# Pairs of batches in a Winograd product: running sums in one bank, LoRA sums moved to phases five and six, GpSimd sums moved to VectorE

### Which function is being tuned?

```python
def cond(x, weight, bias, lora_a_weights, lora_b_weights, scaling_factors, adapter_id):
    base = jnp.einsum('bsi,oi->bso', x, weight) + bias
    a_sel, b_sel = lora_a_weights[adapter_id], lora_b_weights[adapter_id]
    scale = scaling_factors[adapter_id]
    low = jnp.einsum('bsi,bri->bsr', x, a_sel)
    delta = jnp.einsum('bsr,bor->bso', low, b_sel)
    return base + scale[:, None, None] * delta

def ffn(x, codes, absmax, bias):
    w = (NF4[codes.reshape(-1)].reshape(-1, 64) * absmax[:, None]).reshape(codes.shape)
    return jnp.einsum('bsd,od->bso', x, w) + bias

# x: (8, 512, 2048) f32; both weights 2048 x 2048; 8 adapters of rank 16
out = x + ffn(cond(x, weight, bias, lora_a, lora_b, scaling, adapter_id), codes, absmax, ffn_bias)
```

### What was edited?

Apply runs in 28 rounds of two batches: the 14 products of a round go through the seven weight blocks in the order B11, T1, T2, B22, T3, B21, T4, first for one batch and then for the other. P1, P6 (T2), P7 (T3) and P4 (T4) accumulate one after the other in one bank of the batch (`bank_x`), P5 and P3 in `bank_d`, P2 in `bank_y`; VectorE adds the bank's running value to the block in SBUF after the product at which that block needs it, so that the sums U2 and U3 are no longer made apart. The seven operands of x are a ring of seven tiles over the products. The LoRA products go to a pair of banks of their own (`bank_z`) in phases five and six, eight images of two blocks in a round: half are added by VectorE to the blocks in SBUF, the other half (`ext`) to blocks of phase seven's addends, which are loaded from DRAM, added to and stored again through three buffers (`temp`). Phase seven has no LoRA products. The rows of g are split into high and low once, in the first stage, and stored as the image that is loaded later (`gi_d`), instead of being split at each load. GpSimd keeps its DMA issues and the setting of pads; its sums are VectorE's or are gone. Loads and stores of blocks are of 128 x 512 instead of 128 x 1024.

```diff
...
-    HOMES = [[0, 1, 2, 3, 5, 4, 6, 7]]
+    B11, T1, T2, B22, T3, B21, T4 = range(7)
...
+    HOMES = [[0, 2, 3, 4, 1, 5, 6, 7]]
...
-        b11, t3, t1, t2, b21, b22, t4, spare = HOMES[-1]
-        HOMES.append([b11, spare, t1, t2, b21, t3, b22, t4])
+        b11, t1, t2, b22, t3, b21, t4, spare = HOMES[-1]
+        HOMES.append([spare, t2, b22, t1, b11, t3, b21, t4])
...
+    NR = NT // 2
+    RX = 7
+    LOW_AT = (B11, T2, T3, B21)
+    Z_FIRST, Z_ROUNDS = FINAL // 2, 2 * NR
+    Z_SLOTS = [(2, 1, 0, 0), (4, 0, 0, 0), (5, 1, 0, 1), (7, 0, 1, 0), (9, 1, 1, 0), (10, 0, 0, 1), (12, 1, 1, 1),
+               (13, 0, 1, 1)]
+    IMAGES = Z_ROUNDS * len(Z_SLOTS)
+    TEMPS = 3
...
-    HI_LEAD, LO_LEAD = 5, 4
+    SUM_LEAD, HI_LEAD, LO_LEAD = RX - 1, RX - 2, RX - 3
...
+    def images_at(n):
+        q, i = divmod(n, RP)
+        found = []
+        for slot, (when, ext, b, d) in enumerate(Z_SLOTS):
+            r = q - Z_FIRST - when // RP
+            if when % RP == i and 0 <= r < Z_ROUNDS:
+                found.append((len(Z_SLOTS) * r + slot, 2 * (Z_FIRST + r) + b, ext, d))
+        return found
...
         acc, tr_x, tr_q, misc, g_ps = ps[0:2], ps[2:4], ps[4:6], ps[6], ps[7]
-        bank_a, bank_b, bank_c, bank_d = ps[0:2], ps[2:4], ps[4:6], ps[6:8]
+        bank_z, bank_x, bank_d, bank_y = ps[0:2], ps[2:4], ps[4:6], ps[6:8]
...
             def store_g(j):
-                sp.wait_ge(s_gsb, j + 1)
-                sp.dma_start(g_d.rearrange("r (u t e) -> r u t e", t=NS, e=P)[:, :, j, :],
-                             g_sb[:, :].rearrange("r (u e) -> r u e", e=P)).then_inc(s_gst, 16)
+                for half, src, done, firsts in ((HI, g_hi, s_ghi, (0, 2 * R)), (LO, g_lo, s_glo, (R,))):
+                    sp.wait_ge(done, j + 1)
+                    for first in firsts:
+                        for t in range(NB):
+                            dst = gi_d[t, first:first + R, :].rearrange("r (u j e) -> r u j e", j=NS, e=P)[:, :, j, :]
+                            sp.dma_start(dst, src[t * R:(t + 1) * R, :].bitcast(F32).rearrange("r (u e) -> r u e", e=P)
+                                         ).then_inc(s_gst, 16)
...
+            def load_temp(e):
+                it, r, d = ext_block(e)
+                ph, t = divmod(it, NT)
+                if e >= TEMPS:
+                    sp.wait_ge(s_tst[e % TEMPS], 16 * (e // TEMPS))
+                elif e == 0:
+                    sp.wait_ge(s_bst, 32)
+                sp.dma_start(temp[e % TEMPS][:, :], acc_d[Q12 if ph == FINAL // NT else U3, t, r, d]
+                             ).then_inc(s_tld[e % TEMPS], 16)
+
+            def store_temp(e):
+                it, r, d = ext_block(e)
+                ph, t = divmod(it, NT)
+                sp.wait_ge(s_ze, e + 1)
+                sp.dma_start(acc_d[Q12 if ph == FINAL // NT else V1, t, r, d], temp[e % TEMPS][:, :]
+                             ).then_inc(s_tst[e % TEMPS], 16)
...
         @block.gpsimd
         def _(pool):
...
-            def add_u(it):
-                ph = it // NT
-                u = u_sb[it % 2][:, :].unsqueeze(1).to_broadcast([P, 2, QW])
-                pool.wait_ge(s_u2, it + 1)
-                for r in range(2):
-                    pool.wait_ge(s_add[it % 2][r], 16 * adds_before(it))
-                mid = o_sb[it % 2][:, :, :, :].rearrange("p r d o -> p (r d) o")[:, 1:3, :]
-                tt(mid, mid, u, ALU.add).then_inc(s_pu, 1)
-                if ph == NF - 1:
-                    for r in range(2):
-                        pool.wait_ge(s_ext[it % 2][r], 16 * ((it - LAST) // 2 + 1))
-                    mid = e_sb[it % 2][:, :, :, :].rearrange("p r d o -> p (r d) o")[:, 1:3, :]
-                    tt(mid, mid, u, ALU.add).then_inc(s_pu, 1)
-
-            def add_u3(it):
-                ph = it // NT
-                o22, y = o_sb[it % 2][:, 1, 1, :], u3_sb[:, :]
-                pool.wait_ge(s_u3, it + 1)
-                pool.wait_ge(s_p5, it + 1)
-                if ph == 0:
-                    if it >= 2:
-                        pool.wait_ge(s_out[it % 2][1], 16 * (it // 2))
-                    tt(o22, y, p5_sb[:, :], ALU.add).then_inc(s_p22, 1)
-                    return
-                tt(y, y, p5_sb[:, :], ALU.add).then_inc(s_y, 1)
-                pool.wait_ge(s_y, it - NT + 1)
-                if ph == NF - 1:
-                    e22 = e_sb[it % 2][:, 1, 1, :]
-                    tt(e22, e22, y, ALU.add)
-                tt(o22, o22, y, ALU.add).then_inc(s_p22, 1)
-
             pool.wait_ge(s_xst, 16 * UNITS)
             nc.gpsimd.memset(a_st[:, :, 0:8:2, :, :].bitcast(F32), 0.0).then_inc(s_zero, 1)
-            w_t3(0, slice(0, HH - 1))
-            a_difference(0)
...
+            for i in range(2):
+                ins = nc.gpsimd.memset(g_b[i][:, :].bitcast(F32), 0.0)
+            ins.then_inc(s_zero, 1)
 
...
+            def first_sum(it, pos, r, d, bank, done):
+                b, o = it % 2, o_sb[it % 2][:, r, d, :]
+                dve.wait_ge(s_prod, number(it, pos) + 1)
+                if it >= NT:
+                    dve.wait_ge(s_block[b][r][d], loaded(it))
+                    tt(o, bank[b][:, :], o, ALU.add).then_inc(done, 1)
+                else:
+                    if it >= 2:
+                        dve.wait_ge(s_block[b][r][d], stored(it - 2))
+                    nc.vector.tensor_copy(o, bank[b][:, :]).then_inc(done, 1)
+
+            def next_sum(it, pos, r, d, bank, before, done):
+                o = o_sb[it % 2][:, r, d, :]
+                dve.wait_ge(s_prod, number(it, pos) + 1)
+                dve.wait_ge(before, it + 1)
+                tt(o, bank[it % 2][:, :], o, ALU.add).then_inc(done, 1)
...
+            def second_next(it, pos, r, d, bank, before, done):
+                if it < LAST:
+                    return
+                e = e_sb[it % 2][:, r, d, :]
+                dve.wait_ge(s_prod, number(it, pos) + 1)
+                dve.wait_ge(before, it - LAST + 1)
+                tt(e, bank[it % 2][:, :], e, ALU.add).then_inc(done, 1)
+
+            def add_p1(it):
+                first_sum(it, B11, 0, 0, bank_x, s_y11)
+                second_first(it, B11, 0, 0, bank_x, s_f11)
...
+            def add_u2(it):
+                first_sum(it, T2, 0, 1, bank_x, s_y12)
+                second_first(it, T2, 0, 1, bank_x, s_f12)
+
+            def block12(it):
+                next_sum(it, B22, 0, 1, bank_d, s_y12, s_o12)
+                second_next(it, B22, 0, 1, bank_d, s_f12, s_e12)
+
+            def block22(it):
+                next_sum(it, T3, 1, 1, bank_x, s_y22, s_o22)
+                second_next(it, T3, 1, 1, bank_x, s_f22, s_e22)
+
+            def block11(it):
+                next_sum(it, B21, 0, 0, bank_y, s_y11, s_o11)
+                second_next(it, B21, 0, 0, bank_y, s_f11, s_e11)
+
+            def block21(it):
+                first_sum(it, T4, 1, 0, bank_x, s_o21)
+                second_first(it, T4, 1, 0, bank_x, s_e21)
...
-            def block22(it):
-                dve.wait_ge(s_l22, it - FINAL + 1)
-                dve.wait_ge(s_p22, it + 1)
-                out_block(it, 1, 1, bank_b, s_o22)
-
-            def second11(it):
-                dve.wait_ge(s_diff, 4 * (it - LAST) + 1)
-                second_block(it, 0, 0, bank_a, s_o11)
-
...
+            def add_lora(image, it, ext, d):
+                dve.wait_ge(s_z, image + 1)
+                for r in range(2):
+                    if ext:
+                        e = ext_number(image, r)
+                        dve.wait_ge(s_tld[e % TEMPS], 16 * (e // TEMPS + 1))
+                        target, done = temp[e % TEMPS][:, :], s_ze
+                    else:
+                        target, done = o_sb[it % 2][:, r, d, :], s_zo
+                        if (r, d) == (1, 0):
+                            dve.wait_ge(s_block[it % 2][r][d], loaded(it))
+                        else:
+                            dve.wait_ge({(0, 0): s_y11, (0, 1): s_o12, (1, 1): s_o22}[r, d], it + 1)
+                    tt(target, bank_z[r][:, :], target, ALU.add).then_inc(done, 1)
...
             for n in range(PRODUCTS):
-                it, pos = divmod(n, NF)
-                ph, t = divmod(it, NT)
-                if pos == 0 and it:
+                q, i = divmod(n, RP)
+                ph, qq = divmod(q, NR)
+                it = 2 * q
+                if i == 0 and q:
                     block21(it - 1)
-                    if it > LAST:
-                        second11(it - 1)
-                        second22(it - 1)
-                if pos == 1 and it > LAST:
-                    second12(it - 1)
-                if pos == 2 and it > LAST:
-                    second21(it - 1)
-                if pos == 4:
-                    make_u(it)
-                if it + 1 < ITERS and pos in (T3 + 1, T1 + 1, T2 + 1, B22 + 1):
-                    x_block_sum(it + 1, pos - 1)
-                if pos == 5 and ph:
-                    block11(it)
```

(218 more changed lines are left out.)

924 lines of the change are left out of this document (465 added, 459 removed).

### What did one profiled run look like?

The page is one execution under the profiler, slowest core; times in us unless marked ns, Lnnn a source line. Parts: engine busy times, 40 slices in busy tenths (PEclk is TensorE's granted clock), DMA queues, the critical chain, the costliest instruction groups (busy, mean ns, idle before and its releaser), DMA issues.

```text
span 2324.2 us, 26660 instructions
## 1 busy us (share of the span) xinstructions
PE 2109.5 (91%) x9552; PEld 1712.9 (74%) x9552; DVE 1728.1 (74%) x2267; ACT 894.3 (38%) x1379; POOL 482.1 (21%) x272
## 2 busy tenths in 40 slices
PE   4899999999999998999799799799989969967887
PEld 3777788787787876788688688678768858845665
DVE  8888789869874646656867966976787797776665
ACT  7644555545553223323322322422333343332221
POOL 4100000000000002101323522442422232233333
PEclk7999999999999999999999899999989989978888
DMA  9688799989888987334353454435435635544444
GB/s 262 225 233 239 229 259 262 251 250 269 252 249 251 243 247 212 108 120 158 111 181 140 147 178 155 160 130 183 165 135 187 213 107 173 173 177 152 161 165 158
DMA packets 328442, 445.74 MB, mean 192 GB/s; under 512 B 19144, under 2 KB 220040, under 8 KB 325112
## 3 DMA queue, kind: packets, MB, share of 16 engines
q1 hardware_dynamic: 325000, 433.01, 59.6%
q0 software_dynamic: 3312, 11.03, 1.5%
HBM read 284.58 MB, written 160.45 MB: 191 GB/s over the span
## 4 chain that ended last, share of the span: by engine, by line
PE 59%; issue 17%; DVE 11%; DMA 6%; POOL 6%; ACT 1%; SPq 0%; POOLq 0%; DVEq 0%; ACTq 0%
PE ps L1577 18%; PE ps L1579 18%; PE ps L1578 18%; DVE wb L1269 3%; PE ps L1620 2%; PE ps L1592 2%; DMA xc_d<-rq 2%; DMA rq<-xc_d 2%; DVE xs L1304 1%; POOL u_sb L786 1%; POOL o_sb L791 1%; POOL e_sb L774 1%; ACT wq_nat_w L847 1%; POOL o_sb L769 1%; DMA code_w<-in_L_ffn_codes_dram 1%
## 5 line engine op out<-in xcount | busy, mean ns | idle before, releaser
L1577 PE MATMUL ps<-wb,xs 128*128 128x512 f32 x1568 | 638.5, 407 | 78.2 <-DVE wb L1269 49.8
L1578 PE MATMUL ps<-wb,xs 128*128 128x512 f32 x1568 | 631.7, 403 | 0.0
L1579 PE MATMUL ps<-wb,xs 128*128 128x512 f32 x1568 | 629.5, 401 | 0.0
L1577 PE MATMUL ps<-wq,tile 128*128 128x512 f32 x1088 | 469.7, 432 | 11.1 <-DVE tile L1163 11.1
L1579 PE MATMUL ps<-wq,tile 128*128 128x512 f32 x1088 | 428.6, 394 | 0.0
L1578 PE MATMUL ps<-wq,tile 128*128 128x512 f32 x1088 | 427.2, 393 | 0.0
L1577 PEld LDWEIGHTS ps<-wb,xs 128*128 128x128 f32 x1568 | 307.9, 196 | 148.0 <-DVE wb L1269 54.6
L1579 PEld LDWEIGHTS ps<-wb,xs 128*128 128x128 f32 x1568 | 306.7, 196 | 67.5
L1578 PEld LDWEIGHTS ps<-wb,xs 128*128 128x128 f32 x1568 | 308.3, 197 | 59.6
L925 ACT CAST xs<-xr 128x512 fp32r<-128x512 f32 x224 | 136.5, 622 | 482.5 <-DVE xr L1287 235.1
L1577 PEld LDWEIGHTS ps<-wq,tile 128*128 128x128 f32 x1088 | 206.0, 189 | 80.2 <-issue 14.1
(11 more groups left out here) (124 smaller groups left out, 2695.0 us busy)
## 6 DMA issues: line engine op xcount, KB each, us to landing
raw<-in_L_cond_weight_dram SPq DMA_DIRECT2D x128, 512.0 KB, 5.7
x_raw<-xc_d SPq DMA_DIRECT2D x112, 512.0 KB, 4.2
o_sb<-acc_d SPq DMA_DIRECT2D x96, 512.0 KB, 5.2
xc_d<-rq SPq DMA_DIRECT2D x26, 1792.0 KB, 8.0
acc_d<-o_sb SPq DMA_DIRECT2D x64, 512.0 KB, 4.1
wc_d<-cs SPq DMA_DIRECT2D x62, 448.0 KB, 6.7
x_nat<-in_x_dram SPq DMA_DIRECT2D x104, 256.0 KB, 4.6
wr<-wc_d SPq DMA_DIRECT2D x24, 1024.0 KB, 6.7
```

The lines of the kernel that those rows point to most:

```text
L1577: nc.tensor.matmul(out_ap, t_hi, m_hi, start=first, stop=False, skip_group_check=onto)
L1578: nc.tensor.matmul(out_ap, t_hi, m_lo, start=False, stop=False, skip_group_check=onto)
L1579: return nc.tensor.matmul(out_ap, t_lo, m_hi, start=False, stop=last, skip_group_check=onto)
```

### How fast was the old version?

| what | value |
|---|---|
| median of 3 runs | 2325.09 us (2321.11 to 2329.95) |
| profiled execution, its own time | 2326.04 us |
| its span in the trace | 2324.2 us |
| granted TensorE clock, mean over the span | 0.955 |
| TensorE matmul busy | 2109.5 us (91%), 9552 instructions |
| VectorE busy | 1728.1 us (74%), 2267 instructions |
| ScalarE busy | 894.3 us (38%), 1379 instructions |
| GpSimd busy | 482.1 us (21%), 272 instructions |
| mean DMA rate | 192 GB/s |

### What happened to the run time?

Faster: a run takes 3.7% less time than it did.

The changed kernel took 2238.63 us, median of 4 runs (2235.31 to 2247.45), against 2326.11 us before: a ratio of 0.963, 95% interval 0.960 to 0.967, or 87 us less. Its profiled execution took 2235.92 us, with a span of 2233.8 us.

What follows compares the result with a forecast made beforehand. TensorE was taken to bound the kernel, losing time to waits on VectorE's sums. Phase seven minus 64 us, phases five and six minus 40, the first four minus 25 and stores plus 5 made minus 124: 2200 us, range 2145 to 2285.

Steps and rivals of the forecast that it cites:

- four terms of the sum: Phase seven minus 64 us, phases five and six minus 40, phases one to four minus 25, first-stage stores of g plus 5.
- the contention: GpSimd's sums: beside them one VectorE subtraction of 512 elements takes 2.31 us where another sum that size takes 0.69.
- the step of one product's slack for every sum: In apply, each sum gets one product of the other batch as slack; fewer waits give phases one to four about 25 us.
- the step that failed: Phases five and six give back about 40 us, gaining least because VectorE is nearly full there.
- the forecast's own strongest way to the other side: Phases five and six: TensorE waits at LoRA pairs for VectorE's bank emptying and stored blocks; ends near 2350 us; slower 0.10.

### Why the prediction held in its total and missed in its parts

The forecast was 2200 us in a range of 2145 to 2285, faster with a chance of 0.85, and the kernel took 2238.63 us. The direction and the range held, the range in part by luck. Of the four terms of the sum, which made minus 124 us, one had the wrong sign, one was nearly seven times too small and two were little more than half of what was measured. In the traces two terms came out 65 us better than forecast together and two 99 us worse, which left a gain of some 90.

The main cause of the gain is phase seven, forecast to fall by 64 us, which fell by 112.5 (274.3 to 161.8 us). Its iterations had been some 31 us long where TensorE's products alone need 19.0. Two things lengthened them. The LoRA work: with all of it left out of phase seven of the kernel before, the phase took 211.7 us, 62.6 less; with the second LoRA products alone left out it took 31.1 less. And GpSimd's sums: cut to one column they gave 37.4 us with the LoRA work in place, and 28.8 more where it was out. The two meet in one wait: TensorE stood idle for 22.2 us ahead of LoRA products whose banks VectorE had still to read, and either edit ends that wait. With both out phase seven took 182.9 us at 19.0 us an iteration. So 91.4 of the 112.5 us are these two. The remaining 21.1 us lie in the first iteration of the phase: it took 42.6 us there against 19.4 us in the changed kernel, with TensorE waiting for split weights. Some 10 of them may be moved and not saved, as the last iteration of phase six is that much longer in the changed kernel (32.5 against 22.9 us).

What TensorE did with the 112.5 us is read from the traces, with a matmul's time taken from its start to the next start, less the idle time. Its waits fell by 57.8 us (60.4 to 2.6), the products themselves by 25.9 at the higher clock (0.99 granted against 0.85), the LoRA matmuls and those that lay out their low stack by 24.7, and the tail behind the last product by 4.1. Of the 24.7, 17.3 us are LoRA products, and these came back in phases five and six.

The forecast had the LoRA work and the contention among its reasons, so the mechanism was right and the size was off, in both of its ends: it took 239 us for the phase from a window that began 35 us inside it (274.3 us), behind most of the long first iteration (52.8 us), and it put the phase after the change at 175 us, 13 more than the 161.8 measured.

GpSimd's sums beside the changed phase seven, as many and as wide as before but on scratch tiles, cost 9.1 us only. VectorE's low split of a loaded x tile rose from a mean of 0.68 to 1.12 us, and VectorE had slack for part of it; but the sums also cost VectorE less there, 14 us of busy time where they had cost it 36.5 before. How much of the 37.4 us is longer VectorE operations and how much is VectorE's wait for GpSimd's results was not separated. The Trainium skill, "SBUF — State Buffer", section "SBUF: two separate sides", says that VectorE and GpSimd share one pair of ports under an exclusive lock, which a VectorE operation with two SBUF inputs takes against a GpSimd operation that reads SBUF. The traces agree: beside GpSimd's sums operations with two SBUF inputs took up to 2.9 us in phase seven and up to 5.1 at a boundary between phases, beside a sum of 128 x 2048, and those that read a PSUM bank stayed at 0.68 to 0.69.

Phases one to four were forecast at minus 25 us for fewer waits and gave 41.7. Fewer waits it was, but not by the step of one product's slack for every sum: inside a phase, from the third iteration to the seventh, one took 21.0 to 21.4 us before and 20.6 and 21.8 in turn after. The gain lies at the boundaries between phases. The first iteration of phases two to four took 33.2 to 36.1 us before and 22.4 after; the waits that the profile lists for these three phases fell from 40.4 to 14.2 us. Of the 40.4, 18.0 were for split weights, and these are gone; for 22.4 the profile names no releaser. Giving the sums of the weights T3 and T4 back to GpSimd cost 16.3 us in phases one to four together, so the engine is the smaller part. That the later place of T3 in the order is the larger part was argued from this and not tried by itself.

Phases five and six were forecast at minus 40 us, a term for which the forecast gave no row, and rose by 30.6 (372.8 to 403.4 us): the step that failed. It went wrong in two places. The forecast had said that the number of LoRA products stays as it is. That is so in the kernel, but not in these phases: they had 64 and have 128, which took 17.2 us more of TensorE's time (15.2 to 32.4), and the forecast charged only VectorE for them. And the waits did not fall. VectorE, reckoned nearly full there, is busy for 154.5 of 202 us in phase five; but TensorE's waits rose from 30.9 us, for split weights and the low stack, to 42.5 us, all ahead of the LoRA products, most of them for VectorE to empty the one pair of LoRA banks. This was the mechanism of the forecast's own strongest way to the other side, at a third of the price that it had put there (2 us for each of 64 images). The last 2 us of the rise are products at a slightly slower pace.

Two parts of this wait were measured: taking VectorE's LoRA sums off the stored blocks' loads gave back 11 us, and putting the LoRA sums ahead of one block sum that waits for a product gave back 10. Whether the two add up was not tried; some 31 us of these waits would be left even then. What makes the first and the last two iterations of each phase the longest (26 to 32.5 us, the others 21.4 to 25.8) is open: VectorE's order around the weight splits at the boundary is a suspicion, not shown.

The first stage was forecast at plus 5 us for more and smaller stores of g and cost 33. In each of its four quarters 24 issues hold SyncE's queue (16.0 to 18.6 us), VectorE waits for the last to land (6.8 to 15.6 us), and the products come some 10 us late, four times. With the same bytes in 3 issues a quarter, apply started 40 us earlier and the kernel took 2198.6 us, a ratio to the kernel before of 0.948 (0.945 to 0.951). The term named the cause and mis-sized it: it had no row for what one issue costs the queue.

### What carries over to other kernels?

Price a stage by what TensorE alone needs for it (19.0 us an iteration here in the last phase, 21.0 where the LoRA A products run beside) and ask which wait keeps it from that; slack that is added to iterations that already run at that pace gains nothing. Work that a change moves from one stage to another is a term in both: the 64 moved LoRA products took 17 us with them. Count DMA issues on a queue that also feeds the stage: 24 small stores held it for 18.6 us where 3 larger ones took 3.5. When a result in PSUM must be added by an engine that works in order, look at what stands ahead of that sum in its program, since the next matmul into the bank waits for that too: here turning two sums round cut a wait of 2.18 us to 0.69.

### What did the runs show of the hardware that was not expected?

- GpSimd's sums lengthened only VectorE operations with both operands in SBUF: a mean of 2.15 us for the subtraction that makes the x operand of T2 before against 0.68 after, while sums out of PSUM stayed at 0.68 to 0.69 us in both.
- An issue of a store of 16 rows held SyncE's queue for mostly 0.6 us and up to 1.5; a store of 128 rows, with eight times the bytes, for 0.6 to 2.6 us.
- Behind waits of 2.18, 2.81 and 4.17 us five to eight matmuls of 128 x 512 stood 0.43 us apart instead of 0.23, which is the lower of the two clock levels.
